# Attention in a vision kernel: Y2 in PSUM bank 7, normalisation on VectorE, x turned one round ahead; in the tokenizer the first statistics operation ahead of the second turn of z

## The diff under test

In the tokenizer `statistics` is split, and its first operation is issued on VectorE ahead of the second turn of z in the cycles without a head. In attention, the product Y2 of the feed-forward's second matmul goes to bank 7 instead of bank 0, with the waits that follow from it; the softmax's normalisation moves from GpSimd to VectorE, and VectorE's variance goes ahead of its coefficient. In the layer-norm rounds TensorE turns the next x before it makes the queries of this one, ScalarE copies the queries one round later, and GpSimd adds the bias to the tokens after all rounds are centred. The position scores are staged in four buffers instead of two. In the first attention round ScalarE copies the values before the exponent.

```diff
--- before.py
+++ after.py
@@ -747,10 +747,12 @@
             v.transpose(zt[:, :, oh, :, :],
                         ps[:, 2:4, :].rearrange("p i (n c) -> p i c n", c=16)).then_inc(zt_done, 1)
 
-        def statistics(u):
+        def first_statistics(u):
             need(dve, rs_done, u + 1)
             v.scalar_tensor_tensor(out=newt[:], in0=ps[:, 0, :], scalar=EPS, in1=rstd[:], op0=ALU.add, op1=ALU.mult
                                    ).then_inc(st_done, 1)
+
+        def statistics(u):
             need(dve, st_done, NST * u + 1)
             v.scalar_tensor_tensor(out=newt[:], in0=newt[:], scalar=-0.5, in1=rstd[:], op0=ALU.mult, op1=ALU.mult
                                    ).then_inc(st_done, 1)
@@ -816,10 +818,14 @@
                 if fresh(m):
                     centred(m, 10)
                     centred(m, 11)
+            if now and (turning or not last):
+                first_statistics(u)
             if following:
                 turn_z(u + 1, 1)
             if last and not turning:
                 token_start(u - 1)
+                if now:
+                    first_statistics(u)
             if now:
                 statistics(u)
         token_end(CYCLES - 1)
@@ -1032,6 +1038,9 @@
     routed, w, coef = sb("routed", [P, TL, D]), sb("wgt", [P, TL]), sb("coef", [P, TL])
     above, same = sb("above", [P, TL, S]), sb("same", [P, TL, S])
     hid = sb("hid", [P, 2, RT])
+    pos_out = [pos_s[:, 0], pos_s[:, 1],
+               att[:].rearrange("p a i s -> p (a i s)").rearrange("p (t m) -> p t m", t=TL),
+               att_t[:].rearrange("p n a t -> p (n a t)").rearrange("p (t m) -> p t m", t=TL)]
     ty, xa = sb("ty", [P, TL, D]), sb("xa", [P, TL, D])
 
     scr_p = a["scr_p"]
@@ -1044,7 +1053,7 @@
                                               sem("a_rs"))
     a_nw, a_x, a_xt, a_xtc, a_q, a_qc, a_bo = (sem("a_nw"), sem("a_x"), sem("a_xt"), sem("a_xtc"), sem("a_q"),
                                                sem("a_qc"), sem("a_bo"))
-    p_mm, p_v, p_a, p_out = sem("p_mm"), sem("p_v"), sem("p_a"), [sem("p_out0"), sem("p_out1")]
+    p_mm, p_v, p_a, p_out = sem("p_mm"), sem("p_v"), sem("p_a"), [sem(f"p_out{n}") for n in range(4)]
     pos_ld, q_mm, k_mm, v_mm, q_c, k_c, v_c = (sem("pos_ld"), sem("q_mm"), sem("k_mm"), sem("v_mm"), sem("q_c"),
                                                sem("k_c"), sem("v_c"))
     sc_mm, added, top_r, shifted, exp_c, total_r, inv_r, att_n = (
@@ -1094,9 +1103,9 @@
         for n in range(S // TL):
             sp.wait_ge(p_v, 2 * (n + 1))
             sp.wait_ge(p_a, 2 * (n + 1))
-            sp.dma_start(scr_p[:, TL * n:TL * (n + 1), :], pos_s[:, n % 2, :, :]).then_inc(p_out[n % 2], 16)
-        for n in range(2):
-            sp.wait_ge(p_out[n], 16 * (S // TL // 2))
+            sp.dma_start(scr_p[:, TL * n:TL * (n + 1), :], pos_out[n % 4]).then_inc(p_out[n % 4], 16)
+        for n in range(4):
+            sp.wait_ge(p_out[n], 16 * (S // TL // 4))
 
         def load_pos(g):
             need(sp, added, 2 * g)
@@ -1132,14 +1141,18 @@
             m.then_inc(done, 1)
 
         pe.wait_ge(ones_set, 2)
-        for o in range(ROUNDS):
+        def turn_x(o):
             pe.wait_ge(a_x, o + 1)
             need(pe, a_xtc, o - 1)
             transposes(xb[:, o % 2], 4 * (o % 2), a_xt)
+
+        turn_x(0)
+        pe.wait_ge(s2_v, 5)
+        for o in range(ROUNDS):
+            if o + 1 < ROUNDS:
+                turn_x(o + 1)
             pe.wait_ge(a_xtc, o + 1)
             need(pe, a_qc, o - 1)
-            if o == 1:
-                pe.wait_ge(s2_v, 5)
             for n in range(2):
                 m = mm(bk(4 * (o % 2) + 2 + n), w_t[:, 1, :], xn[:, RT * o + CH * n:RT * o + CH * (n + 1)],
                        start=True, stop=True)
@@ -1164,7 +1177,8 @@
             m.then_inc(q_mm, 1)
 
         def keys(g):
-            need(pe, y2b, g - 2)
+            need(pe, added, 2 * g)
+            need(pe, hid_c, 2 * (g - 2))
             for n in range(2):
                 m = mm(bk(n), w_t[:, 2, :], xn[:, RT * g + CH * n:RT * g + CH * (n + 1)], start=True, stop=True)
             m.then_inc(k_mm, 1)
@@ -1173,6 +1187,7 @@
             if half == 0:
                 pe.wait_ge(att_n, g + 1)
                 need(pe, h4_r, g)
+                need(pe, y2b, g - 1)
             elif scores is not None:
                 pe.wait_ge(q_c, scores + 1)
             else:
@@ -1204,6 +1219,8 @@
             pe.wait_ge(x5_r, g + 1)
             if context is not None:
                 pe.wait_ge(at_c, 2 * context + 1)
+            else:
+                need(pe, y2b, g)
             transposes(x5, 6, x5t_mm)
 
         def context_of(g, scores):
@@ -1229,7 +1246,7 @@
             elif scores is not None:
                 pe.wait_ge(added, 2 * scores + 2)
             else:
-                need(pe, y2b, g)
+                need(pe, hid_c, 2 * g)
             for c in range(2):
                 m = mm(bk((0 if half else 2) + c), w1[:, P * half:P * (half + 1)], x5_t[:, CH * c:CH * (c + 1)],
                        start=True, stop=True)
@@ -1265,7 +1282,7 @@
             pe.wait_ge(hid_c, 2 * g + 2)
             for n in range(TL):
                 for c in range(2):
-                    m = mm(bk(0)[:, D * n:D * (n + 1)], hid[:, c, P * n:P * (n + 1)], w2[:, c, :],
+                    m = mm(bk(7)[:, D * n:D * (n + 1)], hid[:, c, P * n:P * (n + 1)], w2[:, c, :],
                            start=(c == 0), stop=(c == 1))
             m.then_inc(y2_mm, 1)
 
@@ -1353,10 +1370,10 @@
                 variance(o)
         for c in range(0, S // 2, 2):
             n = c // 4
-            if n >= 2 and c % 4 == 0:
-                dve.wait_ge(p_out[n % 2], 16 * (n // 2))
+            if n >= 4 and c % 4 == 0:
+                dve.wait_ge(p_out[n % 4], 16 * (n // 4))
             dve.wait_ge(p_mm, c + 1)
-            v.tensor_copy(pos_s[:, n % 2, 2 * (c % 4):2 * (c % 4) + 2, :].rearrange("p a b -> p (a b)"), bk(c % 8)
+            v.tensor_copy(pos_out[n % 4][:, 2 * (c % 4):2 * (c % 4) + 2, :].rearrange("p a b -> p (a b)"), bk(c % 8)
                           ).then_inc(p_v, 1)
         dve.wait_ge(s3_in, (NSET3 + 1) * 16)
         dve.wait_ge(a_bo, ROUNDS)
@@ -1411,6 +1428,10 @@
             dve.wait_ge(total_r, g + 1)
             v.reciprocal(inverse[:], total[:]).then_inc(inv_r, 1)
 
+        def normal(g):
+            dve.wait_ge(inv_r, g + 1)
+            v.tensor_tensor(att_v, att_v, per_row(inverse[:]), ALU.mult).then_inc(att_n, 1)
+
         def centre_x5(g):
             dve.wait_ge(sum_r, g + 1)
             need(dve, hx_p, g)
@@ -1438,7 +1459,7 @@
         def bias_y2(g):
             dve.wait_ge(y2_mm, g + 1)
             need(dve, res, g)
-            v.tensor_tensor(ty[:], bk(0).rearrange("p (n d) -> p n d", d=D), per_feature(rows[:, 2, :]), ALU.add
+            v.tensor_tensor(ty[:], bk(7).rearrange("p (n d) -> p n d", d=D), per_feature(rows[:, 2, :]), ALU.add
                             ).then_inc(y2b, 1)
 
         for r in range(ROUNDS + 2):
@@ -1456,14 +1477,15 @@
                 sums(scores)
             if context is not None:
                 centre_x5(context)
+            if scores is not None:
+                normal(scores)
             if feed is not None:
                 rank(feed)
             if context is not None:
                 square_sums(context)
+                variance_x5(context)
             if feed is not None:
                 coefficient(feed)
-            if context is not None:
-                variance_x5(context)
             if feed is not None:
                 bias_y2(feed)
 
@@ -1475,8 +1497,8 @@
         g.memset(xn[D:D + 1, RT:], 1.0).then_inc(ones_set, 1)
         pool.wait_ge(ones_set, 2)
         pool.wait_ge(s3_in, (NSET3 + 1) * 16)
+        pool.wait_ge(a_cen, ROUNDS)
         for o in range(ROUNDS):
-            pool.wait_ge(a_cen, o + 1)
             g.tensor_tensor(tok[:, o], tok[:, o], per_feature(rows[:, 0, :]), ALU.add).then_inc(a_bo, 1)
 
         def last_sums(n):
@@ -1499,22 +1521,14 @@
             pool.wait_ge(ties, n + 1)
             g.tensor_tensor(above[:], above[:], same[:], ALU.add).then_inc(rank_p, 1)
 
-        def normal(n):
-            pool.wait_ge(inv_r, n + 1)
-            att_v = att[:].rearrange("p a i s -> p (a i) s")
-            row = inverse[:].rearrange("p (n a) -> p n a", a=1).broadcast_to([P, 4 * TL, S])
-            g.tensor_tensor(att_v, att_v, row, ALU.mult).then_inc(att_n, 1)
-
         for r in range(ROUNDS + 3):
-            scores, _, feed, last = groups(r)
+            _, _, feed, last = groups(r)
             if last is not None:
                 pool.wait_ge(hx_p, last + 1)
                 last_sums(last)
             if feed is not None:
                 route(feed)
                 tie(feed)
-            if scores is not None:
-                normal(scores)
 
     @block.scalar
     def _(act):
@@ -1542,21 +1556,20 @@
```

(18 more changed lines are left out.)

## What the kernel has to compute

```python
# tokenizer: x is (128, 64, 64, 3), 32 channels
h = layer_norm(x @ fc0_w + fc0_b)
for i in range(4):
    x_ft = rfft2(h)                                   # only 2 x 12 by 12 modes are kept
    x1 = irfft2(complex mixing of channels, mode by mode)
    h = layer_norm(x1 + conv_w[i] @ h + conv_b[i]);   h = gelu(h) if i < 3
h = gelu(h @ fc1_w + fc1_b); h = gelu(h @ fc2_w + fc2_b); h = h @ fc3_w + fc3_b     # (128, 64, 64)
# attention: 64 tokens of 64 features, 4 heads of 16; x = layer_norm(layer_norm(h)) * gamma + beta
q, k, v = x @ Wq.T + bq, x @ Wk.T + bk, x @ Wv.T + bv
pos = (rel @ Wpos.T + bpos).reshape(64, 64, 4, 16)
scores = (einsum(q + u_bias, k) + einsum('bhtd,tshd->bhts', q + v_bias, pos)) / 4
h = h + (softmax(scores) @ v) @ Wo.T + bo
# feed-forward on x5 = layer_norm(h)
w = x5 @ wr + br;  keep the 31 largest w of each image
h = h + x5 + (where kept: (gelu(x5 @ w1 + b1) @ w2 + b2) * w)
```

## Baseline

| | |
|---|---|
| median of 3 runs | 4989.09 us (4976.91 to 4990.64) |
| profiled execution, its own time | 4959.87 us |
| span of the profiled execution | 4958.0 us |
| TensorE clock granted, mean | 0.853 of full |
| busy: TensorE matmul, VectorE, ScalarE, GpSimd | 85%, 59%, 64%, 14% |
| 4600 to 4650 us, the layer-norm rounds | granted clock 0.50, TensorE busy 39.7 us of 50 |
| 4650 to 4700 us, mostly position scores | granted clock 0.88, TensorE busy 41.4 us of 50 |
| 4750 to 4900 us, steady attention rounds | granted clock 0.69, 0.86 and 0.86 in stretches of 50 us |

### Its profile

The page is one execution under the profiler, slowest core; times in us unless marked ns, Lnnn a source line. Parts: engine busy times, 40 slices in busy tenths (PEclk is TensorE's granted clock), DMA queues, the critical chain, the costliest instruction groups (busy, mean ns, idle before and its releaser), DMA issues. The chain is left out here.

```text
span 4958.0 us, 195694 instructions
## 1 busy us (share of the span) xinstructions
PE 4190.1 (85%) x92010; PEld 1942.8 (39%) x92010; DVE 2921.9 (59%) x2761; ACT 3172.5 (64%) x2452; POOL 686.9 (14%) x230
## 2 busy tenths in 40 slices
PE   6778787888888888888888888888888888887798
PEld 2344444322344444222344444222344444322466
DVE  6878877221877776221777777221877777221466
ACT  5455565788656666778666666788656666787344
POOL 1111111000211111000111111000211111000133
PEclk8779887999788888999788888999778888999678
DMA  2434433100233333100233333100233333100321
GB/s 53 138 105 127 125 90 121 57 10 5 75 94 114 105 96 98 53 10 5 74 95 107 112 96 97 53 10 5 74 95 112 108 96 98 39 6 3 107 42 29
DMA packets 372450, 364.30 MB, mean 73 GB/s; under 512 B 240831, under 2 KB 307775, under 8 KB 370239
## 3 DMA queue, kind: packets, MB, share of 16 engines
q1 hardware_dynamic: 371646, 351.78, 25.0%
HBM read 244.73 MB, written 106.95 MB: 71 GB/s over the span
## 5 line engine op out<-in xcount | busy, mean ns | idle before, releaser
L835 POOL TENSOR_TENSOR xsq<-h 128x2048 f32<-128x2048 f32 x160 | 576.3, 3602 | 3920.5 <-ACT h L847 3920.5
L847 ACT ACTIVATE h<-ps,cb 128x2048 f32<-128x2048 f32 x320 | 631.8, 1974 | 492.4 <-PE ps L454 451.2
L694 DVE TENSOR_TENSOR h<-ps,h 128x1024 f32<-128x1024 f32 x640 | 738.5, 1216 | 219.2 <-PE ps L473 219.2
L864 ACT ACTIVATE h<-h,bet,gam 128x2048 f32<-128x2048 f32 x320 | 670.5, 2095 | 219.0 <-DVE h L694 219.0
L454 PEld LDWEIGHTS ps<-idft_y,zturn 28*64 28x64 f32 x32768 | 540.1, 193 | 377.8 <-issue 377.6
L454 PE MATMUL ps<-idft_y,zturn 28*64 28x64 f32 x32768 | 587.4, 296 | 61.9 <-issue 61.8
L893 ACT ACTIVATE xsq<-ps,b 128x1024 f32<-128x1024 f32 x512 | 542.3, 1112 | 28.6 <-PE ps L566 28.4
L578 PE MATMUL ps<-xsq,f 128*64 128x512 f32 x2048 | 497.0, 606 | 66.0 <-ACT hturn L903 55.8
L473 PE MATMUL ps<-rstd,selb 32*128 32x512 bf16 x1280 | 284.7, 474 | 296.1 <-DVE h L694 259.5
L771 DVE TENSOR_SCALAR tok<-ps,b 128x512 f32<-128x512 f32 x32 | 24.0, 751 | 855.0 <-PE ps L590 855.0
L747 DVE STREAM_TRANSPOSE zturn<-ps 128x1024 f32<-128x1024 f32 x256 | 319.9, 1249 | 278.5 <-PE ps L542 278.5
(11 more groups left out here) (151 smaller groups left out, 4617.4 us busy)
## 6 DMA issues: line engine op xcount, KB each, us to landing
mix_w<-scr_w SPq DMA_DIRECT2D x336, 384.0 KB, 4.3
scr_x<-xs SPq DMA_DIRECT2D x128, 288.0 KB, 3.7
xm<-scr_x SPq DMA_DIRECT2D x512, 72.0 KB, 2.2
scr_y<-ym SPq DMA_DIRECT2D x96, 384.0 KB, 5.0
yx<-scr_y SPq DMA_DIRECT2D x512, 72.0 KB
mix_w<-in_l_mix SPq DMA_DIRECT2D x48, 384.0 KB, 4.5
scr_w<-mix_w SPq DMA_DIRECT2D x48, 384.0 KB, 2.7
scr_p<-pos_s SPq DMA_DIRECT2D x8, 1024.0 KB, 3.9
```

Of the source, the lines that this page charges most:

```text
L694: v.tensor_tensor(hv, ps[:, 4 + 2 * (j % 2):6 + 2 * (j % 2), :], hv, ALU.mult).then_inc(z_done, 1)
L835: nc.gpsimd.tensor_tensor(sq, hv, hv, ALU.mult).then_inc(sq_half, 1)
L847: s.activation(h[b][:, g, :, w, :], ps[:, 0:4, :], ACT.Identity, bias=cb[:, k:k + 1]).then_inc(y_cp, 1)
L864: s.activation(hv, hv, ACT.Gelu if 0 < k < LAYERS else ACT.Identity, bias=bet[:, k:k + 1], scale=gam[:, k:k + 1]).then_inc(h_done, 1)
```

## Expected

The prediction took TensorE's waits in attention as the main source of time, bounded by VectorE's chain in layer norm. Its terms, 4 + 15 + 15 + 5 + 2 = 41 us, took 4989 to 4948 us, between 4924 and 4972.

## Timing with the edit

New time over old: 0.9926, so faster.

The kernel after took 4943.27 us in the median of 5 runs (4938.43 to 4962.96), the kernel before 4989.09 us (4976.91 to 4994.91). The ratio is 0.9926 with a 95% interval of 0.9909 to 0.9942, so 37 us of 4989, between 29 and 45. The two profiled executions differ by less, 4958.0 and 4936.6 us of span, since the tokenizer was short in that of before: it turned the first x of attention at 4598.9 us, and the one after at 4616.1. Over all traces of this page that moment lies between 4594.0 and 4619.5 us in kernels with the swap, and at 4598.9 and 4606.3 in the two without it, so 17 us between two traces show nothing of the swap.

What follows compares the result with a forecast made beforehand.

Steps and rivals of the forecast that it cites:

- The two large terms: In attention: 15 us from the layer-norm rounds and 15 us from the steady rounds, where the keys wait for Y2's bias.
- The three small ones: Tokenizer swap 4 us, attention's rounds at the start and end 5 us, four position buffers 2 us.
- The swap in the tokenizer: Tokenizer cycles: the pair starts at most 0.12 us earlier, over 104 cycles 12 us at best; 4 us taken.
- The opposite that it named: Tokenizer: turn of z held behind ScalarE's estimate, 0.5 us late in 104 cycles, 52 us lost, 5004 us; slower at 0.03.
- The layer-norm rounds: Eight attention rounds: turning the next x first fills 10.3 us of waits, denser TensorE may leave the lower clock; 15 us.
- The keys behind the bias of Y2: Steady attention rounds: with Y2 in bank 7 keys start behind the queries; about 2.5 us in six rounds, 15 us.
- that balance: Normalisation takes VectorE 2.29 us; coefficient falls from 1.69 us to under 0.5 us, so VectorE's sum hardly changes.
- The first and last rounds: Attention's start and end rounds wait for the normalisation itself; its move gives 1.6 us each in three, 5 us.
- The four position buffers: Attention's position scores, four buffers instead of two: put at 2 us, without a profile row.

## Looking back

### Why the prediction was right, and which of its terms were not

The main cause of the gain is that two waits of TensorE in attention, each 10.3 us in the profile before, no longer hold up the rounds: that for ScalarE's copy xn in the layer-norm rounds, and that of the keys for VectorE's bias of Y2. With them went part of the lower clock at which TensorE worked around them. In the two traces attention falls from 359.1 to 320.5 us, and with everything but the tokenizer's swap in place the kernel was 0.9933 of the one before (0.9914 to 0.9953), against 0.9926 with it.

The forecast was 4948 us, a gain of 41, and 4943.27 was measured, where the ratio gives 37 us (29 to 45). That the two times lie so near is in part luck. The two large terms, 15 us each, came to 12.5 and 16. The three small ones, 11 us together, came to about nothing.

- **The swap in the tokenizer, taken at 4 us: no effect seen.** The forecast saw that both operations run back to back in either order and that TensorE waits for both, with at most 0.12 us a cycle to win, and still booked a third of it. The swap alone measured 1.0008 (0.9994 to 1.0022), so any gain is under 3 us, and any loss under 11. From ScalarE's estimate to TensorE's next pointwise matmul it is 2.69 us before and 2.67 us after in a like cycle. The opposite that it named, VectorE held back behind the estimate, did come, without its price: VectorE stood 155.1 us for the estimates and not 106.6, but 222.5 us and not 278.5 before the turns of z. In the two cycles read, the estimate ends 0.05 us before the transform that the turn of z needs.
- **The layer-norm rounds, taken at 15 us: 12.5.** They fell from 55.5 to 43.0 us. With the old order of TensorE and ScalarE alone put back they took 53.6 us, with GpSimd's adds alone put back 42.3. So the new order, x turned one round ahead and the queries copied one round later, is the cause. The forecast named the wait for xn (10.3 us), the clock and VectorE's chain as the bound. The wait for xn went, but TensorE now waits 12.2 us for VectorE's xb where it had waited 3.7 (3.7 us of both lie ahead of the stretch), so its idle time in the stretch fell only from 11.4 to 9.7 us. The larger part, 10.8 us, is that the same matmuls took 33.3 us and not 44.1, at a granted clock of 0.66 and not 0.50.
- **The keys behind the bias of Y2, taken at 2.5 us in six rounds: 3.2 us in five.** The steady round fell from 27.66 to 24.48 us, 16 us in five rounds, so the term of 15 was right as a sum. With Y2 put back in bank 0 the round was 28.13 us and the keys waited 11.1 us again. With the normalisation put back on GpSimd it was 24.34 us. So bank 7 is the cause in the steady rounds, and the move of the normalisation is worth nothing there: VectorE's 2.28 us for it replace 2.08 us in which VectorE stood still behind GpSimd. The forecast had that balance right and its reason only in part: it is not the coefficient that slows down beside GpSimd, but whichever VectorE operation of the kind that stalls comes first. A round wins more than the keys' wait of 2.6 us because the keys behind that wait ran at the lower clock (3.8 us a round, and 1.9 after), and less than both together because another engine is now the limit: VectorE, which stood 2.8 us a round for TensorE's scores before, starts them without a wait. Its only waits left in a round are 2.4 us for GpSimd and 0.5 us for TensorE, and two rounds of after took 24.43 and 24.42 us although TensorE was busy for 23.3 us of one and 21.7 of the other.
- **The first and last rounds, taken at 5 us: about 1.** The forecast said that they wait for the normalisation itself. Before the change only the last round did, 3.65 us. In the first, TensorE stood 13.32 us for ScalarE's copy of the values, and the turned attention weights followed the keys without a wait. Copying the values before the exponent, which the forecast gave no price, brought the turned weights from 29.1 us after the first queries to 27.7 us (both with the normalisation on GpSimd), and the normalisation on VectorE to 26.6 us; to the first bias of Y2 it is 2.2 us in all (77.3 with the swap alone, 75.1 after). Behind the last round of scores the time between two biases of Y2 was 18.0 us before, 18.0 us with the normalisation on VectorE and Y2 in bank 0, and 19.3 us with bank 7: the turned attention weights write banks 6 and 7 and now wait 4.5 us for the bias of Y2, longer than they had waited for the normalisation. The step missed that bank 7 has a user of its own. The turned weights of the last round before the change, with TensorE's idle time and what ended it in the bracket:

```profile
4911.36 3.35 PE L1183 MATMUL pbank<-ident,att 128*128 128x128 f32 x16 [3.65 <-POOL att L1506]
```

- **The four position buffers, taken at 2 us: nothing.** The scores took 31.1 us before and 32.1 after. TensorE was busy for all but 0.8 us of it before, so more buffers had nothing to free; VectorE's wait of 9.2 us for a buffer, which they did take away, was not TensorE's. The time went with the clock: 32.1 us at 0.91, 31.1 us at 0.94, and 29.3 us at 1.00 in the kernel with GpSimd's adds put back (TensorE's busy time follows the length of the stretch, the granted clock is the third number from the end):

```profile
4659.70:4689.00 29.30, 28.58 (x128) 28.30 (x129) 11.07 (x16) 9.55 (x16) 0.00 (x0) 1.00 0.61 251
```

The first addition of the position scores waits for their load as before, 13.4 us against 12.9.

The rest of the 38.6 us between the two traces is the clock in one stretch. In the 50 us that begin 50 us after the first queries of attention it was (before, then the kernel with the swap alone, whose attention is the same program):

```profile
4735.50:4785.50 50.00, 48.41 (x653) 36.69 (x652) 27.27 (x34) 21.33 (x22) 14.64 (x10) 0.61 0.15 28
```

```profile
4737.80:4787.80 50.00, 45.80 (x723) 34.98 (x722) 36.45 (x42) 29.77 (x28) 17.10 (x12) 0.89 0.26 49
```

At 0.61 TensorE got through 653 matmuls, at 0.89 through 723, and attention took 359.1 and 348.8 us. TensorE was busy for over 90% of either stretch, so it was the clock that set the pace. With 348.8 us in place of 359.1 the gain in the traces is 28.3 us. That is, within 0.2 us, 12.5 in the layer-norm rounds, 16.0 in the steady rounds and 2.2 before the first bias of Y2, less 1.3 at the end and 1.0 in the scores. The ratios of the timed runs give more, 37 us (29 to 45) with the swap and 33 (23 to 43) without it. The kernel after had 0.94 in that stretch, but its attention rounds can have the low clock too. With only the old order of the layer-norm rounds put back, a change that lies ahead of them, they took 258.9 us and not 245.4:

```profile
4755.30:4805.30 50.00, 48.14 (x655) 36.40 (x654) 28.28 (x31) 22.51 (x22) 9.33 (x8) 0.63 0.17 36
```

The attention rounds of before had it in one of two traces, those of after in one of four. Whether the change makes it rarer, and what brings it on, is open.

On the stall beside GpSimd, with the normalisation put back on GpSimd the rows show a VectorE operation of 8 elements a partition, the variance, that lasts 2.08 us and ends when GpSimd's large operation does. In the kernel before it is the coefficient, ahead of the variance, that does so:

```profile
4826.09 2.19 DVE L1431 SCALAR_TENSOR_TENSOR coef<-coef,wgt 128x8 f32<-128x8 f32 x1
4828.21 0.16 DVE L1436 TENSOR_SCALAR ln<-ln 128x8 f32<-128x8 f32 x1
```

The page "SBUF — State Buffer" of the Trainium skill (section "SBUF: two separate sides") says that VectorE and GpSimd share one pair of ports and that "the other fully blocks" for the whole instruction, and that a VectorE operation asks for that pair when it has two SBUF inputs (against a GpSimd operation that reads SBUF) or runs in a two-port mode. The trace agrees: the coefficient (two SBUF inputs) stalled when it came first, and the variance when it did, while the two reductions, with one input each, ran at 0.67 and 0.69 us under the same GpSimd operation. The variance has one input, and no row shows in which mode it ran.

### What to carry to other kernels

Look for a buffer or bank whose release is awaited by work that needs nothing else of it: giving the product another bank saved 3.2 us in each round of 27.7, more than moving any arithmetic here, though the bank's other user must be priced too (1.3 us at the end). When two operations run back to back on one engine and the next consumer waits for both, their order is worth little: here 0.02 us of 2.69 in the cycle read, and nothing that the timed runs could show. A wait that goes away can come back as a wait for the next engine, as with the 12.2 us for xb, so compare idle and busy time of the whole stretch. When an operation leaves GpSimd for VectorE, count both what VectorE takes on and the time in which it had been standing behind GpSimd: here 2.28 and 2.08 us a round. Before laying a difference between two traces to a change, look at the granted clock stretch by stretch.

### What the runs showed of the hardware that was not expected

A VectorE operation that stalls behind GpSimd is charged in the profile as busy, not as idle: in the kernel before the coefficient stood at 1.69 us on average, and is 0.16 us without a large GpSimd operation beside it. Putting the variance ahead of it moved the stall to the variance (2.08 us) and not away.

The granted clock of one and the same program, the attention rounds, differed by stretches from one execution to the next, 0.61 and 0.89 over 50 us with TensorE busy for over 90% of it, and that alone was worth 10 us before the change. After it, 0.63 and 0.94 were worth 13 us.
